# Fixed-point attention: two PSUM banks that change places from slot to slot

### What is the reference?

```python
def make_fxp(x):
    c = CLIP_VAL - EPS              # 8 - 2**-12
    x = jnp.clip(x, -c, c)
    return jnp.trunc(x * SCALE) / SCALE     # SCALE = 4096
qkv = jnp.einsum('bnd,ed->bne', x, w_qkv)   # 16 heads of 64
q, k, v = jnp.split(qkv, 3, axis=-1)
q, k, v = (make_fxp(tohd(q)), make_fxp(tohd(k)), make_fxp(tohd(v)))
dots = make_fxp(jnp.einsum('bhnd,bhmd->bhnm', q, k) * scale)
attn = make_fxp(jax.nn.softmax(dots, axis=-1))
attn = make_fxp(attn)
out = make_fxp(jnp.einsum('bhnm,bhmd->bhnd', attn, v))
out = out.transpose(0, 2, 1, 3).reshape(B, N, h * d)
out = make_fxp(jnp.einsum('bne,de->bnd', out, w_proj) + b_proj)
out = make_fxp(out)
```

### What was edited?

Banks 6 and 7 exchange their roles from one unit, or slot, to the next. The outputs of unit u go to bank 6 + u % 2, the turned values of unit u to bank 7 - u % 2, and the projection of slot v to bank 7 - v % 2. In slot v, then, `weigh` (unit v-4) uses bank 6 + v % 2, and `turn_values` (unit v-2) and `project` use the other one. The waits change with it: `weigh` of unit v waits for `out_moved` v-1 instead of v, and now also for the values of unit v+1 and for the last projection; `turn_values` of unit v, which comes after `weigh` in its slot, now waits for `out_moved` v-2, that is for the outputs that were weighed in the slot before. No work is added or removed on ScalarE, VectorE and GpSimd.

```diff
-        ST, PV, misc = k.PS[:, 4:6], k.ps[6], k.ps[7]
+        ST = k.PS[:, 4:6]
+        def outputs_bank(u):
+            return k.ps[6 + u % 2]
+        def values_bank(u):
+            return k.ps[7 - u % 2]
+        def projections_bank(v):
+            return k.ps[7 - v % 2]
...
             def turn_values(v, projections):
                 p, s = v // GS, v % GS
+                if v >= 3:
+                    pe.wait_ge(k.out_moved, v - 2)
...
-                    mm = nc.tensor.transpose(misc[0:S, j * 128:(j + 1) * 128], VT[:, p % 2, j, s * S:(s + 1) * S], k.IDENT[:, :])
+                    mm = nc.tensor.transpose(values_bank(v)[0:S, j * 128:(j + 1) * 128], VT[:, p % 2, j, s * S:(s + 1) * S], k.IDENT[:, :])
...
-            def weigh(v):
+            def weigh(v, projections):
                 s = v % GS
                 pe.wait_ge(k.copied, v + 1)
-                pe.wait_ge(k.values, v + 1)
-                if v >= 1:
-                    pe.wait_ge(k.out_moved, v)
+                pe.wait_ge(k.values, min(v + 2, UNITS))
+                if v >= 2:
+                    pe.wait_ge(k.out_moved, v - 1)
+                if projections:
+                    pe.wait_ge(k.biased, projections)
...
-                        mm = nc.tensor.matmul(PV[r * 64:r * 64 + 64, j * S:(j + 1) * S], V[:, s, a:a + 64],
+                        mm = nc.tensor.matmul(outputs_bank(v)[r * 64:r * 64 + 64, j * S:(j + 1) * S], V[:, s, a:a + 64],
...
-            def project(g, m, turned):
+            def project(g, m, turned, v):
                 pe.wait_ge(k.out_done, 8 * (g + 1))
+                pe.wait_ge(k.out_moved, min(v - 4, UNITS))
...
-                    mm = nc.tensor.matmul(misc[:, 0:GT], k.WPROJ[:, j, m * 128:(m + 1) * 128], OT[:, g % 2, j, :],
+                    mm = nc.tensor.matmul(projections_bank(v)[:, 0:GT], k.WPROJ[:, j, m * 128:(m + 1) * 128], OT[:, g % 2, j, :],
```

More of the change, by code:

```diff
@@ L477, in _ @@
                 if unit(v - 4):
-                    weigh(v - 4)
+                    weigh(v - 4, projections)
                 if unit(v - 2):
@@ L486, in _ @@
                 if projection_of(v):
-                    project(*projection_of(v), turned)
+                    project(*projection_of(v), turned, v)
                     projections += 1
@@ L515, in _ @@
                         act.wait_ge(k.out_moved, u - 1)
-                    nc.scalar.activation(SO[:, u % 2], PV[:, 0:GT], ACT.Sign).then_inc(k.out_signed, 1)
+                    nc.scalar.activation(SO[:, u % 2], outputs_bank(u)[:, 0:GT], ACT.Sign).then_inc(k.out_signed, 1)
                 if unit(v):
@@ L538, in _ @@
                         act.wait_ge(k.weighted, u - GS + 1)
-                    nc.scalar.activation(V[:, u % GS, :], misc[0:S, :], ACT.Identity, bias=minus_magic[0:S]).then_inc(k.values, 1)
+                    nc.scalar.activation(V[:, u % GS, :], values_bank(u)[0:S, :], ACT.Identity, bias=minus_magic[0:S]).then_inc(k.values, 1)
                 if unit(v - 3):
@@ L556, in _ @@
                         act.wait_ge(k.added, i - 1)
-                    nc.scalar.activation(Z[:, i % 2], misc[:, 0:GT], ACT.Relu, bias=ZB[:, 0, m:m + 1]).then_inc(k.relued, 1)
-                    nc.scalar.activation(ZN[:, i % 2], misc[:, 0:GT], ACT.Relu, bias=ZB[:, 1, m:m + 1],
+                    nc.scalar.activation(Z[:, i % 2], projections_bank(v)[:, 0:GT], ACT.Relu, bias=ZB[:, 0, m:m + 1]).then_inc(k.relued, 1)
+                    nc.scalar.activation(ZN[:, i % 2], projections_bank(v)[:, 0:GT], ACT.Relu, bias=ZB[:, 1, m:m + 1],
                                          scale=-1.0).then_inc(k.biased, 1)
@@ L625, in _ @@
                         dve.wait_ge(k.out_done, o - 1)
-                    nc.vector.scalar_tensor_tensor(CO[:, o % 2], SO[:, o % 2], -HALF, PV[:, 0:GT], ALU.mult,
+                    nc.vector.scalar_tensor_tensor(CO[:, o % 2], SO[:, o % 2], -HALF, outputs_bank(o)[:, 0:GT], ALU.mult,
                                                    ALU.add).then_inc(k.out_moved, 1)
```

### What did one profiled run look like?

One profiled execution on the slowest core, in us unless ns is written; L12 is line 12 of the kernel. 1 busy time (PEld: TensorE's weight loads), 2 busy tenths in 40 slices (PEclk: granted clock), 3 DMA queues, 4 the chain that ended last, 5 costly groups with the idle time before them and its releaser, 6 DMA issues. The chain is left out here.

```text
span 2486.5 us, 47887 instructions
## 1 busy us (share of the span) xinstructions
PE 2141.6 (86%) x18803; PEld 1604.8 (65%) x18803; DVE 1639.2 (66%) x3113; ACT 1246.9 (50%) x2358; POOL 683.6 (27%) x532
## 2 busy tenths in 40 slices
PE   8899999789699999958999677777599997899857
PEld 6777777544388888748889355555376543577545
DVE  1788778479766665752222479999767865799732
ACT  2677777444355554522222377888534412355433
POOL 0677867300000000003332101010100000588534
PEclk9999999799899999978999699898789999899878
DMA  6000000082000000046888200000121000000057
GB/s 226 1 2 2 2 2 2 1 230 68 1 1 1 1 2 1 2 152 228 298 305 285 74 1 10 18 10 18 44 68 49 2 4 1 1 2 2 1 200 259
DMA packets 58634, 160.14 MB, mean 64 GB/s; under 512 B 9275, under 2 KB 37181, under 8 KB 52781
## 3 DMA queue, kind: packets, MB, share of 16 engines
q1 hardware_dynamic: 52268, 140.30, 17.4%
q0 software_dynamic: 6144, 16.79, 1.9%
HBM read 124.98 MB, written 32.08 MB: 63 GB/s over the span
## 5 line engine op out<-in xcount | busy, mean ns | idle before, releaser
L172 POOL TENSOR_TENSOR normed_x<-ln_centred,ln_rstd 128x832 f32<-128x832 f32 x27 | 52.7, 1961 | 1018.2 <-ACT ln_rstd L164 960.2
L318 PE MATMUL banks<-normed_x,weights_a 128*128 128x260 f32 x768 | 208.9, 398 | 4.1 <-PEq L214 4.1
L1937 ACT ACTIVATE w_inner<-w_inner 128x1040 f32<-128x1040 f32 (+31 forms) x256 | 207.2, 867 | 8.3 <-DVE w_inner L2015 4.6
L403 PE MATMUL banks<-normed_x,weights_a 128*128 128x260 f32 x768 | 198.8, 397 | 2.3 <-PEq L214 2.3
L1828 PE MATMUL banks<-w_inner,attn_logit_weights 128*32 128x260 f32 (+25 forms) x2048 | 128.6, 382 | 60.3 <-ACT w_inner L1937 60.3
L2010 DVE SCALAR_TENSOR_TENSOR w_inner<-w_as,pos_term,w_bs 128x520 f32<-128x520 f32 (+31 forms) x256 | 158.0, 625 | 32.6 <-ACT w_bs L1907 20.6
L1625 DVE TENSOR_TENSOR tile_buffers<-tile_act,banks 128x128 f32<-128x128 f32 x160 | 46.1, 288 | 188.3 <-ACT tile_act L1471 188.3
L403 PEld LDWEIGHTS banks<-normed_x,weights_a 128*128 128x128 f32 x768 | 137.4, 191 | 22.6 <-issue 2.5
L1828 PEld LDWEIGHTS banks<-w_inner,attn_logit_weights 128*32 128x32 f32 x2048 | 92.6, 123 | 88.3 <-ACT w_inner L1937 77.0
L318 PEld LDWEIGHTS banks<-normed_x,weights_a 128*128 128x128 f32 x768 | 133.2, 192 | 20.9 <-issue 4.3
L1399 PE MATMUL banks<-tile_buffers,weights_b 128*128 128x128 f32 x992 | 133.7, 283 | 11.3 <-DMA weights_b<-in_experts 9.1
(11 more groups left out here) (369 smaller groups left out, 5388.0 us busy)
## 6 DMA issues: line engine op xcount, KB each, us to landing
weights_b<-in_experts SPq DMA_DIRECT2D x27, 1536.0 KB, 7.9
weights_more<-in_experts SPq DMA_DIRECT2D x13, 1536.0 KB, 7.7
skewed_weights<-weights_b SPq DMA_DIRECT2D x8, 1576.2 KB
weights_b<-in_experts SPq DMA_DIRECT2D x16, 641.0 KB, 5.8
wo_weights<-skewed_weights SPq DMA_DIRECT2D x32, 264.1 KB
patches<-in_patches SPq DMA_DIRECT2D x8, 768.0 KB, 9.3
weights_a<-in_attn_wqkv SPq DMA_DIRECT2D x2, 3072.0 KB, 12.5
moe_shared<-expert_rows SPq DMA_DIRECT2D x12, 512.0 KB, 6.3
```

The lines of the kernel that those rows point to most:

```text
L172: nc.gpsimd.tensor_tensor(dst[:, :, cols[t]], XC[:, t], RB[:, t % 2].unsqueeze(1).to_broadcast([128, KC, FT]), ALU.mult).then_inc(k.normed, 1)
L318: mm = nc.tensor.matmul(bank[:, 0:GT], k.WQKV[:, c, at:at + 128], k.XN[:, c, g * GT:(g + 1) * GT], start=(c == 0), stop=(c == KC - 1))
L403: mm = nc.tensor.matmul(lin[n % 2][:, r, 0:GT], k.WQKV[:, c, at:at + 128], k.XN[:, c, g * GT:(g + 1) * GT], start=(c == 0), stop=(c == KC ...
L1937: nc.scalar.activation(inner, inner, ACT.Gelu).then_inc(k.gelu0, 1)
```

### How fast was the old version?

| | value |
|---|---|
| median of 3 executions | 2487.66 us (2487.63 to 2492.79) |
| the profiled execution, its own time | 2488.33 us |
| its span | 2486.5 us |
| TensorE busy | 2141.6 us (86%) |
| VectorE busy | 1639.2 us (66%) |
| ScalarE busy | 1246.9 us (50%) |
| GpSimd busy | 683.6 us (27%) |
| `weigh` (L455) in the trace, first to last start | 102.0 to 482.4 us |

### Did it help?

Run time stayed within half a per cent, down by 0.33%.

The changed kernel took 2482.61 us (median of 14 executions) against 2489.45 us for the kernel before (median of 14). The ratio is 0.9967, with a 95% interval of 0.9951 to 0.9983: faster by about 8.2 us by the ratio, and by 4.2 to 12.2 us within the interval; the two medians lie 6.84 us apart.

What follows compares the result with a forecast made beforehand. TensorE was taken as the limit through most of the stage. Gains of 4.5 us (seven groups), 1 us (first stretch) and 2 us (tail) made at most 7.5 us, taken as 6 us: 2481.7 us, range 2476.5 to 2486.5 us.

Steps and rivals of the forecast that it cites:

- The limit: Most of this stage: TensorE busy 49.24 of 50 us, nearly all small gaps before the weighing, 15.9 us in 21 waits.
- The wait moves; it doesn't vanish: Weighing to turning of the values: the same wait reappears 0.61 us later, so each shrinks by at most 0.61 us.
- The two gaps it named: Steady slots: waits of 0.40 and 0.31 us before the weighing can vanish, about 0.8 us in eight slots.
- The 0.65 us: Group of eight steady slots: gives back at most some 0.65 us, as turning can't start before VectorE's move ends.
- The forecast that VectorE and GpSimd would lag: Both about 80% busy, lagging a little when TensorE runs ahead: 6 us taken instead of at most 7.5 us.
- The term of 4.5 us for seven periods: Seven groups of eight slots: 4.5 us gained, bounded by 5.3 us of idle over 350 us.
- the first stretch: Stretch before the first projection: the change may add 1 us of gain.
- The end of the stage: Tail of the stage: longer waits (2.26 us) give 0.61 us each; three or four make 2 us.
- The added waits: The two waits added by the change: should be hidden behind matmuls in flight.
- the rival: Unhidden added waits cost TensorE 0.1 us in 64 units of both operations: 12.8 us, 2494.5 us; chance of slower 0.08.

### Why was the prediction right, and where it was off?

**The limit.** The prediction said that TensorE is the limit in this stage and that its gaps stand before the weighing of the values, which waited for VectorE to move the outputs of the unit before. That was right, and the wait is the cause of the gain: with the one wait put back into the weighing, and everything else of the change kept, nothing of the gain was left (436.5 us from the first scores to the end of the layer norm behind the stage, 433.0 before, 425.4 with the change) and the time ratio was 0.9994 instead of 0.9967. With this wait put back as the last of the weighing's waits it was 433.2 us, the kernel before to 0.15 us. The bank exchange is what allows the later wait and does nothing for the time on its own.

**The wait moves; it doesn't vanish.** The prediction said that the wait reappears before the turning of the values, 0.61 us later on TensorE, and that a steady period of eight slots gives at most about 0.65 us of its 0.8 us of gaps, because VectorE's moving is not earlier. (The two gaps it named add up to 0.71 us.) Measured: 49.47 us became 48.74, a gain of 0.73 us, and TensorE's idle time fell from 0.76 to 0.10 of 50 us. What is left is where it was forecast: the turning begins at 195.08, 0.05 us after VectorE is done (195.03). The 0.65 us were slightly too low, because the turning begins sooner behind the moved outputs (0.05 us) than the weighing did (0.15 us), which is about what was missing. The forecast that VectorE and GpSimd would lag and take part of it back did not come true in the steady slots: five periods gave 3.60 us. The term of 4.5 us for seven periods came out as 4.11 us in six, and the first stretch, put at 1 us, gave 1.52 us.

That the wait can't go altogether comes from the bank: the turned values go to the very bank from which VectorE moves the outputs weighed in the slot before. The Trainium skill (PSUM — Partial Sum Buffer, in "PSUM bank collisions raise a hardware error") says that PSUM is to be guarded by bank and quadrant, not by address, so the wait would be needed even if the two used different columns of the bank. No run here tried a kernel without it.

**The end of the stage was mis-sized.** The prediction gave 0.61 us to each of three or four waits, 2 us together. Measured: 4.06 us less, the largest single term. The price of one wait was about right, the count was not. Six of the waits before were longer than 1 us (2.26, 1.15, 1.77, 1.95, 1.60 and 1.60 us, 10.3 of the 15.9 us), and five of them lie in the end of the stage. The stretch that holds these five fell from 25.17 to 22.28 us, 2.89 us or 0.58 us for each.

The single waits gave different amounts, for two reasons that the prediction left out. Where TensorE runs at the lower clock the weighing takes 1.07 us instead of 0.61 (473.05 to 474.12 before), so more of the wait fits into it. And the last two weighings are followed by no turning of values, so their wait isn't postponed but gone. The last slot shows it. Before, ScalarE copied the turned probabilities from 479.96, took the sign of the outputs from 480.56, VectorE moved them from 480.96 to 481.38, and the weighing began at 481.53: 1.57 us after the copy began. After, it began at 473.97 behind a copy from 473.22, in 0.75 us. The sign and the move, 0.82 us in this row, left the chain.

The other 1.17 us of the 4.06 lie in no wait. Two projections in the end of the stage, with the same work, took 5.28 and 6.27 us instead of 5.89 and 6.83, at a mean granted clock of 0.69 and 0.76 instead of 0.62 and 0.70. This part varies: in three kernels with the later wait at the end of the stage the stretch with the five weighings took 22.26 to 22.32 us, while the two projections took 11.6, 11.9 and 12.6 us together, against 12.7 before. With the later wait in the last eight units alone the end was 40.05 us long, with it in all the others alone 44.77 us.

**What was given back.** Of these 4.06 us the layer norm behind the stage took 2.08: it lasted 20.83 us at a granted clock of 0.69, against 18.75 us at 0.91 before. The prediction had no such term. It was seen in two of three kernels with the later wait at the end of the stage (20.83, 20.61, and 19.01 us) and in none of five with the stricter one. In the two long layer norms TensorE ran 10.24 us at the lower level early on, in all the others 3.41 us. Why the clock rose later was not settled. Two misses of the same size and opposite sign, 2 us too little at the end of the stage and 2 us not foreseen behind it, made the sum good, and that was luck: forecast 6 us, 7.6 us between the two traces, 8.2 us by the ratio.

**The added waits.** The prediction held them to be hidden behind matmuls in flight, and named as the strongest way to a slower kernel a cost of 0.1 us for each. In the steady slots of the changed kernel they are hidden. In the end of the stage one of them is not: two weighings waited 0.41 and 1.03 us for ScalarE to read the last projection, whose bank they now write. The same two had waited 1.15 and 1.77 us for the moved outputs before, so the new wait only limits the gain there.

With the weighing's old wait kept, the added wait right behind it did cost TensorE time: 0.11 us each time the old one came late, 0.2 to 0.4 us in a period and 3.5 us in all (2.05 us in the six periods, 1.45 us in the end of the stage). The kernel before with nothing but such a fulfilled wait added lost 3.2 us. The 0.11 us alone don't make these sums: the added wait stands behind 17 of the 21 late ones (there is none ahead of the first projection), which is 1.9 us. In both kernels the end of the stage also had an extra stretch of 3.41 us at the lower clock, which no other kernel had; what brought it there was not tried. In the changed kernel the late wait is no longer in the weighing, and in the turning it stands first. So the rival was real in kind and price (0.11 us where 0.1 was assumed), and wrong in its count: it is paid behind a wait that comes late, 17 times, and not in each of 128 operations.

### What carries over to other kernels?

When one PSUM bank makes the limiting engine wait for its reader, exchanging roles with another bank buys just the work that then fits between the old place of the wait and the new one; look up the operation that inherits the wait, and add up gaps only up to that length. Price the drained slots at the end of a pipeline apart from the steady ones, and count their waits in the timeline: there the reader stands in the chain itself, and the limiting engine may be at its lower clock. When waits are added to an operation, don't put a fulfilled one right behind the one that comes late: here that cost TensorE 0.11 us each time, and moving the late one behind it gave it back.

### What did the runs show of the hardware?

Time from the end of VectorE's move to the start of the TensorE operation that waits for it, in the steady slots: 0.05 us where this wait was the first of three, 0.14 to 0.15 us where it was the last (of three or of four), and mostly 0.26 us, in a few slots 0.29 to 0.41, where it was third of four with a fulfilled one behind it. In the kernels with 0.26 us the late waits ahead of the first projection, where the fulfilled one doesn't exist yet, had 0.14 to 0.15 us. Only the order of the wait calls in the program differs between 0.14 and 0.26 us. Why the first place is the cheapest, with two waits behind it, was not tried further; the first place was seen for the turning alone and the third for the weighing alone. The Trainium skill (Advanced Engine Details and Errata, "Miscellaneous Facts") gives 50 to 100 ns for a sequencer's reading of a semaphore. A step of 0.11 us for one more wait is just above the upper figure, but no run here shows the reading by itself.
